# Opening of a one-core perceiver layer: warm-up matmuls, no clearing of key rows, later table loads, and half of a bias product moved

**Profile.** How to read it: one execution, slowest core, us unless ns; L and a number is a source line. 1 busy time by engine, 2 the same in 40 slices (tenths; PEclk the granted TensorE clock), 3 DMA queues, 4 the chain that set the end, 5 groups by cost and what they waited for, 6 DMA issues and landing times.

```text
span 321.6 us, 6591 instructions
## 1 busy us (share of the span) xinstructions
PE 280.8 (87%) x2199; PEld 231.9 (72%) x2199; DVE 186.2 (58%) x509; ACT 161.3 (50%) x346; POOL 138.6 (43%) x172
## 2 busy tenths in 40 slices
PE   1988999999964998888979789888688999999995
PEld 0576878787752796777967666765465999999993
DVE  2549577777789799999967454763568000000001
ACT  1154588888887797897989702110113221111220
POOL 1955777877785475666557713500231000000000
PEclk9999799999997799999999979997999999999999
DMA  7923144433329601706217099500000043000000
GB/s 209 330 83 108 51 115 130 116 101 113 82 58 368 246 3 30 249 3 198 83 45 234 2 305 409 219 0 0 0 2 0 2 145 119 0 2 0 2 0 33
DMA packets 27745, 33.72 MB, mean 105 GB/s; under 512 B 2180, under 2 KB 24324, under 8 KB 27588
## 3 DMA queue, kind: packets, MB, share of 16 engines
q1 hardware_dynamic: 26112, 30.68, 29.5%
q10 hardware_dynamic: 1608, 2.71, 2.7%
HBM read 31.38 MB, written 0.26 MB: 98 GB/s over the span
## 4 chain that ended last, share of the span: by engine, by line
PE 44%; DVE 24%; issue 6%; POOL 6%; ACT 4%; DVEq 1%; POOLq 0%; ACTq 0%
PE bank L1180 26%; DVE S L843 4%; PE bank L1315 3%; PE bank L1327 3%; DVE S L948 3%; PE bank L1316 3%; PE bank L1264 2%; POOL S L424 2%; POOL S L419 2%; PE bank L1329 1%; PE bank L1529 1%; DVE small L832 1%; ACT S L631 1%; DVE S L960 1%; POOL R L430 1%
## 5 line engine op out<-in xcount | busy, mean ns | idle before, releaser
L1180 PE MATMUL bank<-S 96*128 96x256 f32 (+4 forms) x376 | 87.6, 387 | 5.1 <-DVE S L997 1.9
L1180 PEld LDWEIGHTS bank<-S 96*128 96x128 f32 (+2 forms) x376 | 68.5, 189 | 20.3 <-ACT S L514 4.5
L631 ACT ACTIVATE S<-bank 128x512 f16<-128x512 f32 (+1 forms) x136 | 68.5, 621 | 10.7 <-PE bank L1316 10.4
L462 POOL TENSOR_TENSOR S<-S 128x256 f16<-128x256 f32 x68 | 51.8, 762 | 29.2 <-ACT S L631 18.5
L843 DVE TENSOR_REDUCE S<-bank 128x2 f32<-128x512 f32 (+1 forms) x68 | 46.2, 683 | 1.5 <-PE bank L1264 1.0
L1147 DVE TENSOR_TENSOR S<-bank,S 128x256 f16<-128x256 f32 x9 | 3.8, 424 | 62.9 <-ACT S L687 37.5
L948 DVE TENSOR_TENSOR S<-S 128x256 f16<-128x256 f32 x68 | 32.1, 475 | 8.5 <-PE bank L1329 4.3
L1315 PE MATMUL bank<-S,R 128*128 128x256 f16 x136 | 34.6, 280 | 1.7 <-ACT S L631 1.1
L1316 PE MATMUL bank<-S,R 128*128 128x256 f16 x136 | 34.2, 278 | 0.0
L1327 PE MATMUL bank<-R,S 128*128 128x129 f16 x272 | 32.5, 221 | 1.2 <-POOL S L462 0.9
L1180 PE MATMUL bank<-R,S 128*128 128x256 f32 x144 | 32.6, 380 | 0.0
(11 more groups left out here) (187 smaller groups left out, 443.9 us busy)
## 6 DMA issues: line engine op xcount, KB each, us to landing
R<-in_wo_dram SPq DMA_DIRECT2D x9, 1024.0 KB, 8.3
R<-in_wi_dram SPq DMA_DIRECT2D x5, 1024.0 KB, 13.4
wi_res<-in_wi_dram SPq DMA_DIRECT2D x4, 1024.0 KB, 8.7
S<-in_ctx_dram SPq DMA_DIRECT2D x16, 192.0 KB, 2.8
S<-in_ctxT_dram SPq DMA_DIRECT2D x16, 192.0 KB, 2.8
R<-R SPq DMA_DIRECT2D x13, 128.0 KB
rowv<-in_rows_dram ACTq DMA_DIRECT2D x1, 1280.5 KB, 9.8
S<-in_gates_dram SPq DMA_DIRECT2D x1, 768.0 KB, 4.5
```

What stands on the lines that cost most here:

```text
L462: pool.tensor_tensor(p_lo[:, s, 0:T], prob[:, s, 0:T], p_hi[:, s, 0:T], ALU.subtract).then_inc(sem("plo0_done"), 1)
L631: ins = act.activation(dst[:, s], bank[s % 2], ACT.Exp, scale=1.0 / (RANGE * RANGE))
L1180: ins = pe.matmul(dst, lhsT[k], rhs[k], start=k == 0, stop=k == n - 1)
```

**Old kernel.**

- time, median of 3 runs: 323.79 us (323.52 to 326.13)
- span of the profiled execution: 321.6 us
- TensorE busy: 280.8 us (87%)
- VectorE, ScalarE, GpSimd busy: 186.2, 161.3, 138.6 us
- period of two context groups in the chain of waits (GpSimd line 424 at 56.24 and at 65.09 us): 8.85 us
- a 192 KB context load, issue to landing (median): 2.8 us

**Computes.**

```python
def reference(x, ctx, mask, ...):                      # x [1,256,256], ctx [1,4096,192]
    lat = layernorm(_layernorm(x), ln_l_g, ln_l_b)      # 256 latents
    cn  = layernorm(ctx, ln_x_g, ln_x_b)                # 4096 context rows
    q   = lat @ Wq.T
    kv  = concat([cn @ Wkv.T, lat @ Wlkv.T], axis=1)    # 4352 keys and values, 4 heads of 64
    k, v = split(kv)
    q, k = rmsnorm(q, qn_g) * SCALE, rmsnorm(k, kn_g)
    x   = x + softmax(where(mask, q @ k.T, -max)) @ v @ Wo.T + bo
    x   = x + delta(layernorm(_layernorm(x)))           # 256x256 triangular solve
    x   = x + mlp(layernorm(x))
    x   = x + top1_experts(layernorm(_layernorm(x)))    # 8 experts, 256 -> 1024 -> 256
    return x
```

**Patch.** TensorE runs 60 fp16 matmuls of ones into a spare bank before its first wait on weights. GpSimd no longer clears the query rows and the first half of the key array, and the score matmuls read 66 rows instead of 128. The early row table is loaded after the key weights have landed; the other tables are loaded by the sync queue between context groups, and its loop over groups is written out. The first bias product makes its key half only; the value half follows the last group's keys and values. `wq` and `wl` get semaphores of their own, and some later semaphores are merged under one name (not shown).

```diff
+WARM = 60
 # sync queue
             load_ctx(0, 0)
+            sp.dma_start(wq, v(wqT, ...)).then_inc(sem("wq_in"), 16)
             load_ctx(1, 1)
-            sp.dma_start(wq, v(wqT, ...)).then_inc(sem("latent_weights_in"), 16)
-            sp.dma_start(wl, v(wlkvT, ...)).then_inc(sem("latent_weights_in"), 16)
-            for g in range(4):
+            early = ROW["bo"][0]
+            for g in range(NCP - 2):
                 reload(g, g % 2)
-            with sp.Fori(2, NCP // 2 - 1) as it:
-                for s in range(2):
-                    reload(2 * it + s, s)
-                    copy_high(2 * it + s - 4)
+                if g >= 4:
+                    copy_high(g - 4)
+                if g == 2:
+                    sp.dma_start(colv[:], cols).then_inc(sem("tables_in"), 16)
+                    sp.dma_start(gt_sb[:], ...).then_inc(sem("tables_in"), 16)
+                    sp.dma_start(lrw_sb[:], lrw).then_inc(sem("tables_in"), 16)
+                if g == 4:
+                    sp.dma_start(wl, v(wlkvT, ...)).then_inc(sem("latent_weights_in"), 16)
+                if g == 6:
+                    sp.dma_start(cst[:, C_TRI:], consts[:, C_TRI:]).then_inc(sem("tables_in"), 16)
+                if g == 8:
+                    sp.dma_start(rowv[:, early:], rows[early:].partition_broadcast(P)).then_inc(sem("tables_in"), 16)
 # GpSimd
+            pool.memset(ones16[:], 1.0).then_inc(sem("ones16_set"), 1)
...
-            pool.memset(ones16[:], 1.0)
...
-            pool.memset(qT_max, 0.0)
-            pool.memset(qT_exp, 0.0)
-            pool.memset(per_head_room[:, :, 0:NKEY // 2], 0.0).then_inc(sem("rows_clear"), 1)
-            pool.wait_ge(sem("lat_done"), H2)
-            pool.wait_ge(sem("tables_in"), 80)
+            pool.wait_ge(sem("rows0_in"), 16)
             pool.tensor_tensor(gqk, row("qn_g"), row("kn_g"), ALU.mult)
 # ScalarE
             act.dma_start(xbuf[:], ...).then_inc(sem("x_in"), 16)
-            act.dma_start(rowv[:, 0:early], rows[0:early].partition_broadcast(P)).then_inc(sem("rows0_in"), 16)
             act.dma_start(cst[:, 0:C_TRI], consts[:, 0:C_TRI]).then_inc(sem("ident_in"), 16)
             act.dma_start(mask8, ...).then_inc(sem("mask_in"), 16)
-            act.dma_start(rowv[:, early:], ...)   # and four more tables
             nc.scalar.preload_act_table(ACT.Sqrt)
+            act.wait_ge(sem("wc_in"), 32)
+            act.dma_start(rowv[:, 0:early], rows[0:early].partition_broadcast(P)).then_inc(sem("rows0_in"), 16)
...
-            evac(bw, bank[6][:, 0:512], "bw_mm", 1, "bw_done")
+            evac(bw[:, 0:C], bank[6][:, 0:C], "bw_mm", 1, "bw_done")
...
             square(last, 0)
+            evac(bw[:, C:2 * C], bank[1][:, 0:C], "bw_mm", 2, "bw_done")
 # TensorE
+            pe.wait_ge(sem("ones16_set"), 1)
+            for _ in range(WARM):
+                pe.matmul(bank[5][:, 0:P], ones16[:], ones16[:], start=True, stop=True)
             pe.wait_ge(sem("wg_done"), 1)
             product(bank[7][0:CT], [cmean] * 2, [wc[:, k] for k in range(2)]).then_inc(sem("cmean_mm"), 1)
             pe.wait_ge(sem("bfree_done"), 1)
-            product(bank[6], [bfree[:, k] ...], [wc_raw[:, k] ...]).then_inc(sem("bw_mm"), 1)
+            product(bank[6][:, 0:C], [bfree[:, k] ...], [wc_raw[:, k, 0:C] ...]).then_inc(sem("bw_mm"), 1)
...
             keys_values(last, 0)
+            pe.wait_ge(sem("kraw"), NCP)
+            product(bank[1][:, 0:C], [bfree[:, k] ...], [wc_raw[:, k, C:2 * C] ...]).then_inc(sem("bw_mm"), 1)
...
-                    pe.matmul(..., qT_max[:, h, ...], keyA[:, h, ...])
+                    pe.matmul(..., qT_max[0:KR, h, ...], keyA[0:KR, h, ...])
...
-                    pe.matmul(..., keyA[:, h, at], qT_exp[:, h], ...)
+                    pe.matmul(..., keyA[0:KR, h, at], qT_exp[0:KR, h], ...)
```

More of the change, by code:

```diff
@@ L332, in _ @@
             load_ctx(0, 0)
+            sp.dma_start(wq, v(wqT, "(k p) n -> p k n", k=2)).then_inc(sem("wq_in"), 16)
             load_ctx(1, 1)
-            sp.dma_start(wq, v(wqT, "(k p) n -> p k n", k=2)).then_inc(sem("latent_weights_in"), 16)
-            sp.dma_start(wl, v(wlkvT, "(k p) n -> p k n", k=2)).then_inc(sem("latent_weights_in"), 16)
-            for g in range(4):
+            early = ROW["bo"][0]
+            for g in range(NCP - 2):
                 reload(g, g % 2)
-            with sp.Fori(2, NCP // 2 - 1) as it:
-                for s in range(2):
-                    reload(2 * it + s, s)
-                    copy_high(2 * it + s - 4)
+                if g >= 4:
+                    copy_high(g - 4)
+                if g == 2:
+                    sp.dma_start(colv[:], cols).then_inc(sem("tables_in"), 16)
+                    sp.dma_start(gt_sb[:], v(gateT, "(k p) n -> p k n", p=P)).then_inc(sem("tables_in"), 16)
+                    sp.dma_start(lrw_sb[:], lrw).then_inc(sem("tables_in"), 16)
+                if g == 4:
+                    sp.dma_start(wl, v(wlkvT, "(k p) n -> p k n", k=2)).then_inc(sem("latent_weights_in"), 16)
+                if g == 6:
+                    sp.dma_start(cst[:, C_TRI:], consts[:, C_TRI:]).then_inc(sem("tables_in"), 16)
+                if g == 8:
+                    sp.dma_start(rowv[:, early:], rows[early:].partition_broadcast(P)).then_inc(sem("tables_in"), 16)
             for g in range(NCP - 6, NPAIR - LATE):
@@ L347, in _ @@
             sp.wait_ge(sem("kv_mm"), NPAIR)
+            sp.wait_ge(sem("bw_mm"), 2)
             sp.dma_start(gw, v(gates, "(k p) n -> p k n", p=P)).then_inc(sem("delta_weights_in"), 16)
@@ L453, in _ @@
             value_low(last, 0)
-            pool.tensor_tensor(xbuf[:], xbuf[:], row2("bo"), ALU.add).then_inc(sem("xbo_done"), 1)
+            pool.wait_ge(sem("tables_in"), 80)
+            pool.tensor_tensor(xbuf[:], xbuf[:], row2("bo"), ALU.add).then_inc(sem("bias_added"), 1)
             def prob_low(n, s):
@@ L474, in _ @@
             pool.wait_ge(sem("xx_ready"), 2)
-            pool.tensor_tensor(res2, xx, row2("out_b"), ALU.add).then_inc(sem("xxb"), 1)
+            pool.tensor_tensor(res2, xx, row2("out_b"), ALU.add).then_inc(sem("bias_added"), 1)
             pool.wait_ge(sem("gram_sb"), 1)
@@ L598, in _ @@
                 if g == 1:
-                    act.wait_ge(sem("rows_clear"), 1)
                     act.dma_start(keyA[DH:DH + 1], key_ones).then_inc(sem("keyA_in"), 16)
@@ L638, in _ @@
                     exp_group(P_SLOTS * it + s, s)
-            evac(oT[:, 0], bank[6][:, 0:T], "oT_mm", 1, "oT0_done")
+            evac(oT[:, 0], bank[6][:, 0:T], "oT_mm", 1, "rowsT0_done")
             evac(nT[:, 0], bank[2][:, 0:T], "nT_mm", 1, "nT0_done")
@@ L646, in _ @@
             act.wait_ge(sem("kT_mm"), 1)
-            act.activation(kT[:, 0], bank[4][:, 0:T], ACT.Identity, bias=colv[:, 4:5]).then_inc(sem("kT0_done"), 1)
+            act.activation(kT[:, 0], bank[4][:, 0:T], ACT.Identity, bias=colv[:, 4:5]).then_inc(sem("chan0_done"), 1)
             evac(gram[:, 2], bank[1][:, 0:P], "gram_mm", 2, "gram11_sb")
@@ L665, in _ @@
                                ).then_inc(sem("score_done"), 1)
-            evac(yT[:, 0], bank[6][:, 0:T], "yT_mm", 1, "yT0_done")
+            evac(yT[:, 0], bank[6][:, 0:T], "yT_mm", 1, "rowsT0_done")
             evac(nT[:, 0], bank[2][:, 0:T], "nT_mm", 2, "nT0_done")
             act.wait_ge(sem("hm_mm"), 1)
-            act.activation(hm[:, 0], bank[4][:, 0:T], ACT.Relu, bias=colv[:, 2:3]).then_inc(sem("hm0_done"), 1)
+            act.activation(hm[:, 0], bank[4][:, 0:T], ACT.Relu, bias=colv[:, 2:3]).then_inc(sem("chan0_done"), 1)
             evac(tokT[:, 0], bank[0][:, 0:T], "nT_mm", 3, "nT0_done")
@@ L783, in q_store @@
                 dve.wait_ge(sem("qT_mm"), 1)
-                dve.wait_ge(sem("rows_clear"), 1)
                 link(dve.tensor_copy(v(qT_max[0:KR], "p h t -> p (h t)"), bank[6].bitcast(F16)[0:KR, :]))
@@ L825, in latent_values @@
                 dve.wait_ge(sem("vlo_done"), g - 1)
+                dve.wait_ge(sem("bw_done"), 2)
                 for t in range(2):
@@ L997, in evac @@
                 dve.tensor_copy(dst, src).then_inc(sem(name), 1)
-            evac(oT[:, 1], bank[7][:, 0:T], "oT_mm", 1, "oT1_done")
-            dve.wait_ge(sem("xbo_done"), 1)
+            evac(oT[:, 1], bank[7][:, 0:T], "oT_mm", 1, "rowsT1_done")
+            dve.wait_ge(sem("bias_added"), 1)
             dve.wait_ge(sem("tables_in"), 80)
             def attended(a):
-                dve.wait_ge(sem("att_mm"), a + 1)
+                dve.wait_ge(sem("token_mm"), a + 1)
                 link(dve.tensor_tensor(x1[:, a], bank[a][:, 0:C], xbuf[:, a], ALU.add))
@@ L1009, in _ @@
             dve.wait_ge(sem("kT_mm"), 2)
-            dve.tensor_scalar(kT[:, 1], bank[5][:, 0:T], colv[:, 5:6], None, ALU.add).then_inc(sem("kT1_done"), 1)
+            dve.tensor_scalar(kT[:, 1], bank[5][:, 0:T], colv[:, 5:6], None, ALU.add).then_inc(sem("chan1_done"), 1)
             dve.wait_ge(sem("gram_mm"), 1)
@@ L1061, in _ @@
```

(51 more changed lines are left out.)

**Estimate beforehand.** The prediction took VectorE to bound the first 17 us, and GpSimd and VectorE to pace the context loop. Its terms, 323.8 - 0.2 + 1.2, gave 324.8 us; it forecast 324.4, range 321.2 to 326.6.

**Effect.** The kernel now needs 6.3% more time.

The changed kernel took 344.79 us (median; 344.14 to 346.33) against 323.88 us before in the same session: ratio 1.0632, 95% interval 1.0586 to 1.0679. The profiled execution has a span of 342.4 us, against 321.6.

What follows compares the result with a forecast made beforehand.

Steps and rivals of the forecast that it cites:

- In the steady context loop ... the tables mostly hide between loads: Context loop: GpSimd and VectorE set the pace of 4.43 us a group, so the table loads mostly cost nothing.
- The way to a slower kernel that the prediction named: Context loop: a load waits behind the 1280 KB table, 5.4 us over a group's period, about 330 us; chance 0.16.
- The fall of the clock at group 0: First context group: TensorE idle from about 8.5 us, clock falls to half, 1.2 us lost through the query chain.
- The sum with that term: Whole kernel: 323.8 - 0.2 + 1.2 = 324.8 us, while the stated forecast was 324.4.
- The early row table: Start: issued later, lands at 7.9 to 10.6 us, likeliest 8.6; group 0 starts near 13.1, about 0.2 us won.
- weights at 4.7 us with less traffic: Start: with less table traffic the weights land at an estimated 4.7 us, against 5.61 before.
- What bounds them is VectorE, not TensorE: First 17 us: VectorE's latent norm and column-mean subtraction, ending at 11.58 us, set the time, not TensorE.
- The column-mean product: Start: needed only at 10.30 us, so warming the clock to speed it up buys nothing.
- 66 rows instead of 128 stream as many columns: Score matmuls: fewer rows leave the streamed columns unchanged; no term for it in the sum.
- The value half of the bias product: After the last context group: falls into TensorE's idle time near 92 us; no term for it in the sum.

**Why the prediction was wrong.**

The kernel became 20.9 us slower where no change was forecast (324.4, range 321.2 to 326.6). The main cause is the two moves of table loads, the early row table to behind the key weights and the other tables into the sync queue between context groups: with both undone and the rest of the change kept, the kernel took 328.35 us, so they hold 16.4 of the 20.9 us. Reading 66 rows instead of 128 in the score matmuls holds most of the remainder: that alone made the kernel before 1.0127 times as long (1.0065 to 1.0190), and with both moves undone and 128 rows and the clearing put back the kernel took 325.52 us, a ratio of 1.0033 to before (0.9994 to 1.0072). The warm-up and the late half of the bias, which stay in that last kernel, have no effect on the time that these runs resolve.

- **"In the steady context loop ... the tables mostly hide between loads": this step failed.** It set a transfer against the period of a group, 4.43 us, and left out that the next context load, with a median landing of 2.8 us of its own, is issued behind it. Behind the 1280 KB table a 192 KB context load took 7.82 us, and TensorE waited 4.38 us; behind the 512 KB `wl`, the latents' weights, it waited 2.11 us. With the tables at the start again no wait of TensorE on a load was left between 40 and 95 us, and the kernel took 332.31 us. Moved alone into the kernel before, they made it 332.0 us. The pace was only half read as well. The prediction gave it to GpSimd and VectorE, but in the trace of before TensorE was busy for 43.12 of the 44 us from 44 to 88 us, so it had little slack in which to make up a wait: of the 10.0 us that the changed kernel had lost by group 8, group 10 was still 9.4 us late.
- **The way to a slower kernel that the prediction named, with a chance of 0.16, had the right place and half the mechanism.** It priced a context load behind the 1280 KB table at 5.4 us, about 330 in all, but stopped at the wait. Two waits came, and each left TensorE idle, its granted clock fell from 1.00 to 0.50 (1.2 GHz), and the group that followed took 7.09 and 6.50 us instead of 3.6. The two events cost 5.5 and 6.8 us, read from starts before and after. The Trainium skill, "TensorE: Matmul & The Clock Gate", Part 1, says that the array's clock is halved by default and that activity releases it; the trace agrees on the fall, 1.00 to 0.50 across the idle time from 76 to 80 us.
- **The fall of the clock at group 0, the first of the context, was forecast, but mis-sized: 1.2 us by the prediction, 3.4 measured.** The mechanism was right: after an idle of 5.11 us the group took 6.98 us instead of 3.62, and with that idle time filled by 80 matmuls of ones it took 3.72. The price was taken from a group of 4.80 us at which the clock was back at full speed from about 37 us on, for the last 2.5 us, not from 16 matmuls wholly at half clock, about twice 3.6. The sum with that term came to 324.8; the forecast of 324.4 is 0.4 us under it, for which the prediction gives no ground.
- **The early row table, for which the norm of the latents waits, was forecast to land at 8.6 us, in a band of 7.9 to 10.6; the norm began at 10.23.** The hope behind it, weights at 4.7 us with less traffic, failed: they landed at 5.79 us, 0.2 later than before, though the late tables and the row table were out of their way. Group 0 began 1.4 us later (14.65 against 13.29) instead of 0.2 earlier.
- **"What bounds them is VectorE, not TensorE" did not hold for the start of group 0 before.** VectorE had finished the subtraction at 11.58 us; TensorE was in the bias product until 13.29. With the bias halved and the early row table loaded first again, group 0 began at 11.71 us. Such starts differ by about 1 us from trace to trace: the kernel before with 66 rows in the score matmuls, whose opening is unchanged, began group 0 at 12.26 us.
- **The column-mean product, which the warm-up was to speed up, was off the chain, as forecast.** The warm-up halved it (1.96 us for the four matmuls instead of 3.73), and VectorE was still at the norm.
- **"66 rows instead of 128 stream as many columns": true, and still the time rose.** With 66 rows alone in the kernel before, TensorE's half clock outlasted the 10 us after the first head's queries were turned (mean 0.50); with 128 rows, before and put back, full clock was there from about 4 us on (mean 0.83 and 0.80). What in the chip makes the difference no run shows.
- **The value half of the bias product, now behind the last group, was off the chain, as forecast:** it took 1.03 us of TensorE at 108.45 us, and the first turn of a head's queries came 16.7 us late where the group before it had come 16.5 us late.

The causes are not additive. Loading the early row table first again gained 8.3 us alone, filling TensorE's idle time at the start 10.2, putting the other tables back to the start 12.5; undoing both moves gained 16.4. In the first two of these kernels, where the work behind group 0 began 6.2 and 3.2 us earlier, one context group behind a wait ran slowly instead of two. Why the waits and the falls of the clock came out otherwise stays open.

The warm-up with the shorter bias leaves TensorE without work ahead of group 0. With both table moves undone and 128 rows and the clearing put back, group 0 began at 11.64 us, 1.7 us earlier than before, but after an idle of 2.10 us it ran at half clock for 7.06 us, and the work behind it began at 19.83 us instead of 18.17.

On the queue: with `wl`, the constants and the late row table issued from ScalarE's queue TensorE's waits on context loads fell from 6.5 to 1.2 us, and the kernel took 335.92 us. `wl` and the row table were then also issued 1.8 and 1.9 us earlier, counted from the starts of the groups, so the queue's own share is not shown. The Trainium skill, "DMA: Bandwidth & Descriptors", section "Queues, rings and completion order", says that a transfer engine takes turns between the queues that have work for it. No trace here shows a context load passing the table by that: issued 2.6 us behind the 1280 KB table in the other queue, a load of 192 KB took 6.00 us and landed 1.8 us after the table, as it did when both stood in one queue.

**What to carry to other kernels.**

A large load slipped between prefetches delays the next prefetch: here a load of 192 KB took 7.82 us behind a table of 1280 KB, instead of 2.9. By an estimate from these rows the slack is the period less the landing time of the prefetch, 4.43 - 2.8 = 1.6 us, not the period. Putting such loads ahead of the loop gave 12.5 us back, issuing three of them from another queue and at other moments 8.9. Price a wait of TensorE both with and without the work behind it at half clock: here waits of 2.1 and 4.4 us cost 5.5 and 6.8. Fewer rows in a matmul saved no time here and cost 1.3%, so such a clean-up is timed by itself.

**What the hardware showed that was not expected.**

- Matmuls of 66 rows kept TensorE at half clock longer: across ten traces the clock came back 3.8, 3.9 and 5.7 us after the first head's queries were turned with 128 rows, and 7.5 to 10.8 us after it with 66, by the windows' granted clock. Counted from where the clock fell, the two kinds meet (13.5 us in one trace of each), so the size is rough.
- Waits on loads of 1.39 and 1.51 us left the next group at full speed (3.72 us), waits of 2.11, 3.44 and 4.38 us did not (7.09, 5.41, 6.50), but one of 1.59 us was followed by a group of 5.41 us and one of 2.27 us by a group of 3.72. An idle of 2.10 us ahead of group 0 was followed by 3.72 us with the early row table loaded first again, and by 7.06 us with both moves undone and 128 rows put back. The length of the idle time alone does not tell whether the clock falls.
- Taking tables of 320, 512, 640 and 1280 KB out of the start did not bring the first weights in any earlier (5.79 us against 5.61).
